# Second gathering and neighbours' sums in two short-float passes, packed chunk numbers in the last layer

**Profile.** The page is one execution under the profiler, slowest core; times in us unless marked ns, Lnnn a source line. Parts: engine busy times, 40 slices in busy tenths (PEclk is TensorE's granted clock), DMA queues, the critical chain, the costliest instruction groups (busy, mean ns, idle before and its releaser), DMA issues. The chain is left out here.

```text
span 1202.1 us, 15178 instructions
## 1 busy us (share of the span) xinstructions
PE 1120.4 (93%) x4411; PEld 591.6 (49%) x4411; DVE 830.3 (69%) x1903; ACT 555.9 (46%) x971; POOL 527.5 (44%) x444
## 2 busy tenths in 40 slices
PE   3678888999999999799999999999999999899997
PEld 1133232345444444655555555555555556446664
DVE  5994875874313151678787878787878777848887
ACT  1222333201101211477777777777777754225554
POOL 1000112442433320668886666666666200037773
PEclk9889999999999999999999999999999999999999
DMA  7998996576101021585554444445454020036664
GB/s 273 372 382 336 355 400 234 163 249 217 47 14 44 14 112 77 131 250 108 112 109 98 96 100 95 100 94 102 93 100 91 10 72 2 9 119 197 194 195 137
DMA packets 61141, 177.42 MB, mean 148 GB/s; under 512 B 12773, under 2 KB 13317, under 8 KB 53256
## 3 DMA queue, kind: packets, MB, share of 16 engines
q0 software_dynamic: 32496, 76.65, 26.9%
q1 hardware_dynamic: 28568, 99.80, 22.6%
HBM read 161.36 MB, written 15.05 MB: 147 GB/s over the span
## 5 line engine op out<-in xcount | busy, mean ns | idle before, releaser
L1320 PE MATMUL PS<-wide,hidT 128*128 128x512 f32 x696 | 312.9, 592 | 0.0
L601 POOL DMA_INDIRECT rec_scratch<-rec_src,slot_row x84 | 105.4, 1255 | 241.3 <-DMA rec_scratch<-rec_src,slot_row 203.1
L1320 PEld LDWEIGHTS PS<-wide,hidT 128*128 128x128 f32 x696 | 133.1, 191 | 127.2 <-issue 124.8
L1143 POOL DMA_INDIRECT pair_sum<-table_j,counts_rec x87 | 142.1, 1633 | 27.7 <-issue 26.2
L1256 ACT ACTIVATE wide<-PS 128x512 f32<-128x512 f32 x174 | 104.0, 598 | 105.0 <-PE PS L1306 67.7
L1135 POOL DMA_INDIRECT pair_sum<-table_i,counts_rec x87 | 92.0, 1058 | 120.3 <-PE PS L1306 60.9
L1442 POOL DMA_INDIRECT u_space<-table_j,wide x87 | 90.2, 1036 | 108.8 <-DMA table_j<-agg_rows 81.8
L1261 ACT ACTIVATE wide<-wide,two 128x512 f32<-128x512 f32 x174 | 125.3, 720 | 6.3 <-DVE wide L1194 6.3
L1194 DVE SCALAR_TENSOR_TENSOR wide<-wide 128x512 f32<-128x512 f32 x174 | 120.6, 693 | 6.0
L1266 ACT ACTIVATE wide<-wide 128x512 f32<-128x512 f32 x174 | 109.8, 631 | 5.5
L1152 POOL DMA_INDIRECT rec_scratch<-rec_src,slot_row x84 | 89.8, 1069 | 39.9 <-issue 22.5
(11 more groups left out here) (247 smaller groups left out, 1812.3 us busy)
## 6 DMA issues: line engine op xcount, KB each, us to landing
ring<-basis_rows SPq DMA_DIRECT2D x56, 1024.0 KB, 7.6
ring<-basis_low SPq DMA_DIRECT2D x30, 256.0 KB, 5.9
w_scratch<-stage SPq DMA_DIRECT2D x112, 32.0 KB
rec_scratch<-ring POOLq DMA_DIRECT2D x2, 1496.0 KB, 13.8
counts_rec<-rec_scratch SPq DMA_DIRECT2D x1, 2992.0 KB, 9.5
rec_scratch<-rec_src,slot_row POOLq DMA_INDIRECT x168, 2.2
root<-L_gnn_root SPq DMA_DIRECT2D x2, 1024.0 KB, 6.5
rows_in<-in_rows_in SPq DMA_DIRECT2D x2, 1024.0 KB, 18.7
```

Source lines behind the costliest of these rows:

```text
L601: nc.gpsimd.indirect_dma_start(out=rec3_dram, out_offset=bass.IndirectOffsetOnAxis(ap=slot_row[:, 1, t:t + 1], axis=0), in_=rec, in_offset ...
L1143: nc.gpsimd.indirect_dma_start(out=pair_sum[:, t % GOT3, :], out_offset=None, in_=tables[0][1], in_offset=bass.IndirectOffsetOnAxis(ap=idx ...
L1320: m = nc.tensor.matmul(o, hidT[:, t % 2, k * P:(k + 1) * P], w2[:, k, :], start=False, stop=(k == KT - 1), skip_group_check=True)
```

**Old kernel.**

| what | us |
|---|---|
| median of 3 runs (1205.07 to 1209.03) | 1206.81 |
| the profiled execution's own time | 1203.99 |
| span of the profiled execution | 1202.1 |
| TensorE, VectorE, ScalarE, GpSimd busy in the span | 1120.4, 830.3, 555.9, 527.5 |
| TensorE busy in the 20 us from 340, 360, 380 | 20.0, 20.0, 18.7 |
| VectorE busy in the same three | 5.8, 5.8, 8.0 |
| TensorE, VectorE busy in the 80 us from 1100 | 78.3, 69.7 |
| first start of the second gathering; last add of its result by VectorE | 338.2; 382.6 |
| first and last start of the neighbours' products | 422.8; 444.7 |
| one chunk of the neighbours' result on VectorE, from the add to the normed rows | 3.7 |
| mean of one VectorE add of 128x512, of one ScalarE scaled copy of it out of PSUM | 0.69, 0.69 |

**Task.**

```python
def rgcn_gate_layer(x, row, col, edge_type, basis, att, gate_w, root, bias):   # twice in layer 0
    w = jnp.einsum('rb,bio->rio', att, basis)
    x_j = x[col]
    msgs = []
    for r in range(2):
        gate = jax.nn.sigmoid(x_j @ gate_w[r, :, 0])
        msgs.append(gate[:, None] * x_j @ w[r])
    msg = jnp.where((edge_type == 0)[:, None], msgs[0], msgs[1])
    return segment_sum(msg, row) + x @ root + bias
...
deg = segment_sum(ones, dst); dinv = rsqrt(deg)                                 # layer 1, loops added
agg = segment_sum((embedding @ W_gcn)[src] * (dinv[src] * dinv[dst])[:, None], dst) + b_gcn
return agg @ W_dense + b_dense
...
m_ij = relu(concat([x[src], x[tgt]], axis=1) @ W.T + b)                         # layer 3
return segment_sum(m_ij, src)
```

**Modification.** The rows to be gathered and the counts are now read as short floats (float32r). The rows are split into a rounded part (ScalarE) and the rest (VectorE), and each product is taken twice, once with each part. A count over 4095 does not fit the short type: the largest value of each 128x128 block of counts is found, up to two such blocks in each matrix are split (multiples of 4 stay, the rest goes into a block of its own), and four more products with bank and rows addressed by loaded numbers add what was split off; they are done whether a block is heavy or not. The loops are added to the counts before they are transposed. In the last layer eight chunk numbers come in one word, loaded every eighth tile and shifted and masked for each, and two waits are taken less often.

```diff
+            counts_short = [counts_short_rec[:, NT * NP * r:NT * NP * (r + 1)].rearrange("p (c n) -> p c n", c=NT) for r in range(2)]
+            adj_short = pieces_short[:, 0:ADJ_SLOTS, :].rearrange("p b o -> p (b o)")[:, 0:NT * NP].rearrange("p (c n) -> p c n", c=NT)
+            y_hi, y_lo = (pieces_short[:, 2 * NT * j:2 * NT * (j + 1), :] for j in range(2))
+            y_rows = pieces[:, 2 * NT:4 * NT, :]
...
+            z_hi, z_lo = (pieces_short[:, ADJ_SLOTS + NT * j:ADJ_SLOTS + NT * (j + 1), :] for j in range(2))
...
-                def gathered(c, l):
+                def gathered_first(c):
                     for m_ in range(NT):
-                        if l == 0 and c == 0:
+                        if c == 0:
                             pe.wait_ge(sem("counts"), 2 * NT + m_ + 1)
                         for r in range(2):
-                            m = nc.tensor.matmul(PS[:, c, :], counts[r][:, m_, c * P:(c + 1) * P], (y if l else y_first)(r, m_),
-                                                 start=(l == 0 and m_ == 0 and r == 0), stop=(m_ == NT - 1 and r == 1))
-                    m.then_inc(sem(f"o{l}_mm"), 1)
+                            m = nc.tensor.matmul(PS[:, c, :], counts[r][:, m_, c * P:(c + 1) * P], y_first(r, m_),
+                                                 start=(m_ == 0 and r == 0), stop=(m_ == NT - 1 and r == 1))
+                    m.then_inc(sem("o0_mm"), 1)
+
+                def gathered(c):
+                    for m_ in range(NT):
+                        for r in range(2):
+                            for part in (y_hi, y_lo):
+                                m = nc.tensor.matmul(PS[:, c, :], counts_short[r][:, m_, c * P:(c + 1) * P],
+                                                     part[:, NT * r + m_, :], start=False, stop=(m_ == NT - 1 and r == 1 and part is y_lo), skip_group_check=True)
+                    m.then_inc(sem("o1_mm"), 1)
+
+                def heavy(g):
+
+                    pe.wait_ge(sem("block_heavy"), g + 1)
+                    nc.tensor.matmul(PS[0:1, turn(("heavy", g), alone), 0:N_BLOCKS[g]], one_col[:], heavy_of[g],
+                                     start=True, stop=True).then_inc(sem("side_mm"), 1)
+
+                def rest_numbers(j, at, bound):
+
+                    return pe.value_load(heavy_at[0:1, at + j:at + j + 1], min_val=0, max_val=bound)
+
+                def rest(lhs, c, parts, q):
+
+                    for part in parts:
+                        nc.tensor.matmul(PS[:, bass.ds(c, 1), :].rearrange("p c o -> p (c o)"), lhs,
+                                         part[:, bass.ds(q, 1), :].rearrange("p c o -> p (c o)"),
+                                         start=False, stop=False, skip_group_check=True)
...
@@ -443,23 +499,34 @@
                         pe.wait_ge(sem("summed2"), 2 * NB)
                     for r in range(2):
                         product(c, w_rel[1][:, r, :, :], turn(("Y1", r, c), alone)).then_inc(sem("side_mm"), 1)
+                    if c in HEAVY_AT:
+                        heavy(HEAVY_AT.index(c))
                 pe.wait_ge(sem("root_in"), 32)
                 for c in range(NT):
                     root_rows(c)
-                pe.wait_ge(sem("side_ev"), side["Y1", 1, NT - 1] + 1)
-                for c in range(NT):
-                    gathered(c, 1)
-                    if c:
-                        pe.wait_ge(sem("chunk_rows"), c)
-                        turn_rows(c - 1, turn(("T2", c - 1), alone))
-
-                pe.wait_ge(sem("all_edges"), 1)
+                pe.wait_ge(sem("y_lo"), 2 * NT)
+                pe.wait_ge(sem("rests"), 2)
+                pe.wait_ge(sem("counts_short"), 2 * NT)
+                for j in range(2):
+                    rest(rests[:, j, :], rest_numbers(j, 8, NT - 1), (y_hi, y_lo), rest_numbers(j, 4, 2 * NT - 1))
+                for c in range(NT):
+                    gathered(c)
+                    if c >= 2:
+                        pe.wait_ge(sem("chunk_rows"), c - 1)
+                        turn_rows(c - 2, turn(("T2", c - 2), alone))
+
+                pe.wait_ge(sem("rests"), 4)
                 pairs = [(s, c) for s in range(NT) for c in range(NT)]
                 for n in range(0, NT * NT, 4):
                     bank = turn(("adj", n // 4), alone)
                     for j, (s, c) in enumerate(pairs[n:n + 4]):
                         m = nc.tensor.transpose(PS[:, bank, j * P:(j + 1) * P], all_edges[:, c, s * P:(s + 1) * P], ident[:])
+                    if n + 4 >= NT * NT:
+                        for j in range(2):
+                            m = nc.tensor.transpose(PS[:, bank, (2 + j) * P:(3 + j) * P], rests[:, 2 + j, :].bitcast(F32), ident[:])
                     m.then_inc(sem("side_mm"), 1)
+                pe.wait_ge(sem("chunk_rows"), NT - 1)
+                turn_rows(NT - 2, turn(("T2", NT - 2), alone))
...
                 for c in range(NT):
                     pe.wait_ge(sem("side_ev"), side["T2", c] + 1)
                     product(c, w_both, turn(("YL", c), alone)).then_inc(sem("side_mm"), 1)
-                pe.wait_ge(sem("adj"), NT)
-                for c in range(NT):
-                    pe.wait_ge(sem("x1"), c + 1)
-                    for s in range(NT):
-                        if c == 0:
-                            pe.wait_ge(sem("side_ev"), side["YL", s] + 1)
-                        m = nc.tensor.matmul(PS[:, c, :], adj[:, s, c * P:(c + 1) * P], y(0, s), start=(s == 0), stop=(s == NT - 1))
+                def neighbours(s, c):
+                    for part in (z_hi, z_lo):
+                        m = nc.tensor.matmul(PS[:, c, :], adj_short[:, s, c * P:(c + 1) * P], part[:, s, :],
+                                             start=(s == 0 and part is z_hi), stop=(s == NT - 1 and part is z_lo), skip_group_check=True)
+                    return m
+
+                pe.wait_ge(sem("x1"), NT)
+                pe.wait_ge(sem("adj_rests"), 1)
+                for c in range(NT):
+                    pe.wait_ge(sem("z_lo"), 1)
+                    neighbours(0, c)
+                pe.wait_ge(sem("z_lo"), NT)
+                for j in range(2):
+                    rest(adj_rests[:, j, :], rest_numbers(j, 6, NT - 1), (z_hi, z_lo), rest_numbers(j, 10, NT - 1))
+                for c in range(NT):
+                    for s in range(1, NT):
+                        m = neighbours(s, c)
...
                 sp.wait_ge(sem("sorted1"), 16 * ET)
-                sp.wait_ge(sem("all_edges"), 1)
                 sp.wait_ge(sem("o1_mm"), NT)
                 sp.dma_start(rec, rec3_dram.rearrange("(p t) w -> p t w", p=P)).then_inc(sem("rec_in"), 16)
...
+                def low_parts(n):
+
+                    r, c = n % 2, n // 2
+                    q = NT * r + c
+                    dve.wait_ge(sem("y_hi"), n + 1)
+                    nc.vector.tensor_tensor(y_lo[:, q, :], y_rows[:, q, :], y_hi[:, q, :].bitcast(F32), ALU.subtract).then_inc(sem("y_lo"), 1)
...
+                def largest(g, r):
+
+                    n = NT * NT
+                    at = n * (2 * g + r)
+                    nc.vector.tensor_reduce(block_max[:, at:at + n], blocks[g][:, n * r:n * (r + 1), :], AX_X, ALU.max).then_inc(sem("block_max"), 1)
+
+                def with_loops():
+
+                    nc.vector.tensor_tensor(all_edges[:], counts[0], counts[1], ALU.add).then_inc(sem("all_edges"), 1)
+                    dve.wait_ge(sem("all_edges"), 1)
+                    for s in range(NT):
+                        own = all_edges[:, s, s * P:(s + 1) * P]
+                        nc.vector.tensor_tensor(own, own, ident[:], ALU.add).then_inc(sem("all_edges"), 1)
+                    dve.wait_ge(sem("all_edges"), 1 + NT)
+
+                def mark_heavy(g):
+
+                    dve.wait_ge(sem("block_max"), 2 + g)
+                    nc.vector.tensor_scalar(heavy_of[g], max_of[g], 4095.5, None, ALU.is_gt).then_inc(sem("block_heavy"), 1)
+
+                def heavy_blocks(g):
+
+                    n, here, work = N_BLOCKS[g], found_of[g], max_of[g][0:1, :]
+                    ids, back = slot_of_col[0:1, 0:n], reversed_id[:, 0:n]
+                    first, last = at_f[:, 2 * g:2 * g + 1], at_f[:, 2 * g + 1:2 * g + 2]
+                    b, q, c = (at_f[:, 4 * j + 2 * g:4 * j + 2 * g + 2] for j in range(3))
+                    step = sem(f"heavy_step{g}")
+                    dve.wait_ge(sem("side_ev"), side["heavy", g] + 1)
+                    nc.vector.tensor_scalar(here, here, 0.5, None, ALU.is_gt).then_inc(step, 1)
+                    nc.vector.tensor_scalar(back, ids, -1.0, float(n + 1), ALU.mult, ALU.add).then_inc(step, 1)
+                    dve.wait_ge(step, 2)
+                    nc.vector.tensor_tensor(back, back, here, ALU.mult).then_inc(step, 1)
...
+                    nc.vector.tensor_copy(heavy_at[:].rearrange("p (j n) -> p j n", j=3)[:, :, 2 * g:2 * g + 2],
```

(147 more changed lines are left out.)

50 lines of the change are left out of this document (29 added, 21 removed).

**Predicted.** TensorE was taken to bound the stretch from 320 to 460 us and the last layer. From 1206.8 us, 22 (30 less 8 given back) and 3 for the last layer came off: 1182 us, range 1174 to 1194.

**Effect.** New time over old: 0.9743, so faster.

The changed kernel takes 1176.3 us in the median of 8 runs, the kernel before 1207.1; the ratio is 0.9743, with a 95% interval of 0.9726 to 0.9760. The profiled execution of the changed kernel took 1178.68 us, its span is 1176.8 us.

What follows compares the result with a forecast made beforehand.

Steps and rivals of the forecast that it cites:

- The pace of the products: Gathering and neighbours' sums: a float32 product takes 0.88 us, a short-float pair 0.47 to 0.50; gains about 20 and 10 us.
- The additions before the gathering hidden: Before the gathering: added work mostly hidden; both places' eight split-off products cost 2 us, number loads with checks 2 to 3.
- The neighbours' sums: Neighbours' sums: 25 products lose about 10 us, less this place's share of 8 us given back in both places together.
- VectorE's pace: Neighbours' sums: VectorE needs 3.7 us for a chunk, TensorE only 1.9, so the turns of chunks wait some 2.5 us.
- The last layer: Last layer's 87 tiles: TensorE bounds at about 1.35 us a tile; fewer loads and waits gain 2 to 4 us.
- The way to the other side: Layer 0: VectorE's heavy-block chain delays gates and gathering 25 us or more, sorted records end the phase; 1212 us, slower 0.02.

**Why it came out so.**

**Main cause of the outcome.** The kernel went from 1207.1 to 1176.3 us. The second gathering is bound by TensorE, and its 50 products, taken as two short-float products each, take 23.5 us instead of 43.4. With only the gathering put back to one float32 product (on the rounded rows) the changed kernel took 1193.0 us instead of 1176.3, and its stretch from the products with root, which stand in front of the gathering, to the neighbours' sums of layer 1 101.2 us instead of 81.2. The second cause is the last layer: on the kernel before, its part of the change alone (packed chunk numbers, rarer waits) took the time from 1207.35 to 1198.6 us and the loop over the 87 tiles from 118.7 to 109.9. The forecast was 1182 us, 5.7 too many, and the last layer's gain was forecast 6.1 us too small; the rest of the sum came out, in part by luck.

**The pace of the products: right.** The forecast took two records of the profile, of 0.44 us each, for a float32 product and 0.47 to 0.50 us for a pair of short-float ones, and expected 20 us from the gathering. The trace has 0.87 and 0.47, and with the gathering alone put back to float32 its stretch was 20 us longer.

**The additions before the gathering hidden: right.** The additions are the treatment of counts over 4095: finding and splitting heavy blocks on VectorE, and four products on TensorE whose addresses are numbers loaded from memory on the chip. The forecast put four such products and their number loads at some 2 us of TensorE's path here. With the treatment taken out entirely, the stretch that holds the gathering went from 81.2 to 80.1 us only, and the new order of transposes and turns gave about as much back: with float32 products but all else as in the changed kernel the stretch took 101.2 us, 101.8 before. TensorE's sequencer made the first number load 7.2 us ahead of its product, while products with root were still queued.
**The neighbours' sums: the wrong step inside a right sum.** The forecast took 10 us off for the passes, and gave back 8 us in both places together for split-off products, number loads, the wait for the last z_lo (the rest of the rows, which VectorE makes) and VectorE's pace; by its prices some 5 of the 8 fell here, so some 5 us of gain were left. The stretch gained 1.3. Its 21.5 us are 2.9 of first products; 4.1 (411.2 to 415.3) of waiting, four loads and four split-off products; 3.0 until VectorE adds the first chunk, the clock at half for most of it; then three times VectorE's 3.6 us for a chunk; and 0.6 up to the end of a transpose. Three terms make up the 8.7 us that were lost of the 10. First, loads, split-off products and the wait cost 3.6 us at the full clock: the stretch took 20.1 us with them and the clock at full, and 16.5 with the treatment of large counts taken out. The forecast had some 2.5 to 3. The loads are dear here and cheap before the gathering, since here the sequencer waits for the last z_lo first and the queue runs empty. Second, the fall of the granted clock, 1.4 us in the profiled execution, was not forecast; the trace of the kernel with only the gathering put back to float32, which has the same code here, does not have it. Third, VectorE's pace cost some 3.5 us (an estimate: 16.5 less 50 products at 0.235 and three groups of transposes at 0.42 to 0.44), against 2.5 forecast. With the sums put back to float32 and the loads kept, the stretch took only 24.6 us. The forecast for both places came out (22 us, 22.6 by the trace from the root products to layer 2) by luck: the gathering's stretch gained 20.6 us where some 18 were forecast, this one 1.3 where some 5 were, and 0.7 came on the way into layer 2, where traces of the same layers differ by more.

**The last layer: the term that was mis-sized.** The forecast read one gap between products: from the first to the second of the two products that pick a tile's own rows (own_hi, own_lo) 0.33 us, where its like takes 0.25. From it, it gave 2 to 4 us. The loop gained 9.1. The larger gap lay behind the four transposes that stand before every fourth tile's own products, 1.05 us to own_lo before and 0.72 after in the mean of 21 places, and was not looked at: it holds 7.0 us of the gain, and the place that was read, behind the short-float sum of every fourth tile, 2.3. With only the packed numbers the loop took 110.6 us, with only the rarer waits 115.9, with both 109.9. So the load of a number for each tile held TensorE up, though TensorE counted as busy for 78.3 of 80 us: in this profile a short wait between pipelined products lies inside their modelled durations and shows mostly as a distance of starts. The trace shows the way of it. In the kernel before, a tile's own product started only when the sequencer had loaded its number (0.30 us), worked out and checked the address and taken a separate wait (0.05 us): from the start of the load to the start of own_hi it was 0.84 to 0.90 us in 79 of 87 tiles, and own_hi came 0.37 us behind the last transpose in a place where it comes 0.03 us behind it now. With one load for eight tiles this chain is off the path, and making the waits rarer then gave 0.7 us and not 2.8.

**The way to the other side: not taken.** The forecast's danger was VectorE's chain of tiny steps (finding and splitting heavy blocks) holding up the gates of layer 0, and GpSimd's sorting of the edge records ending the phase, at 1212 us. With the chain and all that hangs on it taken out the kernel was 5.0 us faster, and by the traces that lies at TensorE's loads and products and not in layer 0's gates; the products for layer 2's tables began 15.7 us earlier in the span (at 429.9 us, 445.6 before), and the way from there into layer 2 took 50.3 us, 51.0 before, so nothing waited for the sorting.

**What stays open.** The start up to the products with root differs by 6.2 us between the two traces, and by up to 3.2 us among traces of kernels whose first layers are the same. Besides these two, the traces of the new layers read 324.1 to 324.7 us there and those of the old ones 323.2 to 324.2. Whether the change costs a microsecond there isn't settled. Nor is it settled why the clock fell before the neighbours' sums in the changed kernel's trace and not in the one with the float32 gathering, nor in how many executions it falls, since each kernel has one trace.

**What to carry to other kernels.**

Where the stationary side is exact in the short type, splitting the moving rows in two nearly halves a float32 product's time on TensorE (0.87 to 0.47 us here), and the gain comes whole only where TensorE ends last and nothing drains the queue. Pack several of the numbers that address products in one word, or load them while work is queued; the same loads cost little behind queued work, and TensorE 1.0 to 1.4 us of idle time for each pair with the queue empty. Loading them before the sequencer's last wait would follow from this; no run here tried it. Judge how much time TensorE loses by the distance of starts against its like, at every kind of neighbour in the loop, and not by its busy share.

**What the runs showed of the hardware.**

- Two idle pieces of TensorE, 1.37 and 0.99 us, with two short products between them, were followed by a granted clock of 0.50 from 414 to 416 us and 0.67 from 416 to 418 us, so at 1.2 GHz for some 3 us, which cost 1.4 us. In another kernel's trace, with the same code in this place, idle pieces of 1.39 and 1.04 us, with two short products between them too, left the clock at 1.00; so did one of 0.61 us with the neighbours' sums in float32, and pieces of up to 1.15 us in the kernel without these loads. So the idle pieces alone do not settle whether the clock falls; what else does, the runs do not show.
- On TensorE's sequencer a number load took 0.30 us (0.295 to 0.318 in 87 of them), its register operations 0.15, a wait with a record of its own 0.05. Making the waits rarer and making the loads rarer on the same sequencer gained 2.8 and 8.1 us alone, and 8.8 together.
- A longer product cost little where it covered a wait: with the neighbours' sums in float32, nine products of 0.87 us and not 0.47 stand before the first chunk is whole, 3.6 us more, and it was whole 9.8 us after the first product, against 8.7 us with short floats and the clock at full, and 10.0 where the clock fell.
